# Four-tile phases from tile 4 to 24 in blocks of two, with VectorE adding half of GpSimd's tile pairs

## The chip, the cores and the metric

One Trainium2 chip runs the same program on 8 cores. Each core owns 512 of the 4096 nodes. The metric is device microseconds of the slowest core.

## The reference, cut to what matters

```python
# adj: 4096 x 4096 float32, x: 4096 x 256 float32
def gcn(x, A, W):
    dinv = (A.sum(axis=1) + 1) ** -0.5
    return relu(dinv[:, None] * (A + I) * dinv[None, :] @ x @ W)
x1 = layernorm(x + gcn(x, adj, L0_weight))
# second layer: attention over adj != 0 and a plain sum adj @ x1, each for a core's own rows
out = layernorm(x1 + layer1(x1, adj, ...))
```

Every core computes the whole first layer (all 4096 rows, since the second layer needs them all) and then the second layer for its own 512 rows.

## The kernel before, in words

A tile is 128 nodes, a chunk 512. The first layer is `agg[i] += block(i, t) @ sta(t)` for 8 chunks i of output rows and 32 tiles t of source nodes. `sta(t)` is x·W of tile t times `dinv` of its nodes, kept as a high and a low part (`sta_hi`, `sta_lo`). Each block of the adjacency is likewise split in a high part (`part_hi`, ScalarE, `high`) and a low part (`part_lo`, VectorE, `low`), and TensorE makes three products of a pair for each half of the features: 12 matmuls of 512 columns for a block of two tiles, 24 for one of four (`unit`).

The tiles are taken in phases (`PHASES`). In a phase the units run over the 8 chunks and, in each, over its groups of tiles; at the end of a chunk VectorE adds the two PSUM banks to `agg` (`keep`, L605; copies in the first phase, L603). Chunks use the bank pairs `bank_l` and `bank_a` in turn, so a chunk may begin when the chunk two before it has been kept. In phases of two tiles a chunk is one unit. The order on VectorE is: `low(u)`, at the last unit of a phase also `stationary_low` (one L631 for each tile of the next phase), then the keeps of units up to u-2. Third from the end of a phase it runs `degrees(k+1)`.

A phase can start only when its `dinv` are known, that is when the row sums of its tiles are complete. These come from two sides. ScalarE sums pieces of 1024 columns of the rows (`row_sum`, L843) from the phase's first tile to column 4096 (all columns while that tile is below 4). For the columns to the left, GpSimd adds the transposed blocks that pass by for the main product into `deg_left` (`left_sum`, L980, one addition of 512 columns for each tile of a "summed" unit), and TensorE sums those over partitions (`left_degrees`, L501, five units from the end). GpSimd also adds the identity to diagonal blocks (`diagonal`, L967) and computes `dinv` (`roots`, L989). Then ScalarE makes `sta_hi` and VectorE `sta_lo`. x·W itself is made by Y units (L517): four of two tiles ahead of everything, the others inside the phases.

All loads are issued in one fixed order by SyncE (`phase_steps`): a unit's block, then the row pieces that go with it. The row pieces of phase k+1 are spread over the units of phase k but the last three (`room = len(units) - AHEAD`). ScalarE works through its units and pieces in the same order. There are 6 places of two tiles for blocks (a place is free when `low` and, for a summed unit, GpSimd's sum are done) and 4 places for row pieces. From `PHASES[LAST]`, tiles 24 to 32, on, units are four tiles wide and the second layer is woven in.

After phase `SETUP - 1` VectorE makes `a_rep` (L716), and at the end of phase `SETUP` TensorE makes the score rows (L542), for which VectorE waits.

Of the kernel before, what the change touches and what calls it, by code (L numbers as in the profile page):

```python
# [36 lines left out]
EPS = 1e-5  # L37
SLOPE = 0.01

PHASES = [(0, 2), (2, 4), (4, 6), (6, 8), (8, 10), (10, 12), (12, 14), (14, 16), (16, 20), (20, 24), (24, 32)]  # L40
LAST = len(PHASES) - 1
FIRST_SUMMED = 1
LAG = 3
# [26 lines left out]

def groups(k):
    a, b = PHASES[k]
    return [(t, min(t + RT, b)) for t in range(a, b, RT)]


def row_pieces(k):
# [4 lines left out]

EARLY_Y = 4

XT_LOADS = [(0, 2, -2), (2, 8, -1), (8, 12, 3), (12, 16, 5), (16, 20, 6), (20, 24, 8), (24, 32, 9)]
SETUP = 6

X_LOADS = [(0, 8, 0), (8, 24, 3), (24, 32, 6)]

# [13 lines left out]
class Unit:  # L104
# [3 lines left out]
    def __init__(self, kind, k=None, i=None, g=None, c=None, b=None):  # L108
        self.kind, self.k, self.i, self.g, self.c, self.b = kind, k, i, g, c, b
        self.tiles = groups(k)[g] if kind == "L" else BATCHES[b][1:] if kind == "Y" else (RT * c, RT * c + RT)  # L110
        self.count = self.tiles[1] - self.tiles[0]
        self.width = self.count * (D if kind == "Y" else CHUNK)
        self.ends = kind == "L" and g == len(groups(k)) - 1
        self.diagonal = kind == "L" and self.tiles[0] // RT == i
        self.summed = kind == "L" and summed(k, i)


def plan():

    units = [Unit("Y", b=b) for k in range(EARLY_Y) for b in batches_of(k)]  # L120
    for k in range(LAST):
        of_phase = [Unit("L", k, i, g) for i in chunk_order(k) for g in range(len(groups(k)))]
        for m, b in enumerate(batches_of(k + 1) if k + 1 >= EARLY_Y else []):
            of_phase.insert(4 + 2 * m, Unit("Y", b=b))
        units += of_phase


    def own(i):
        last = [Unit(kind, c=c) for c in range(CHUNKS - LAG, CHUNKS) for kind, c in (("A", c), ("E", c - 1))]
        c = i - LAG  # L130
        if c < 0:
            return []
        now = ([Unit("E", c=c - 1)] if c else []) + [Unit("A", c=c)]
        return now if i < CHUNKS - 1 else now + last + [Unit("E", c=CHUNKS - 1)]

    for i in range(CHUNKS):
        units += [Unit("L", LAST, i, g) for g in range(len(groups(LAST)))]
        units += own(i)
    held = {}
    place = result = diagonals = sums = 0  # L140
    loads, holders = [0] * RAW, [None] * RAW
    part_place, part_holders = 0, [None] * PARTS
    for n, u in enumerate(units):
        u.n = n

        places = -(-u.width // (2 * CHUNK))
        part_place += part_place % places
        u.part_place = part_place % PARTS
        mine = slice(u.part_place, u.part_place + places)
        u.parts_before = max([old.n for old in part_holders[mine] if old], default=None)  # L150
        part_holders[mine] = [u] * places
        part_place += places
        if u.kind in "LA":
            place += place % places
            u.place = place % RAW
            mine = slice(u.place, u.place + places)
            u.before = [old for old in holders[mine] if old]
            holders[mine] = [u] * places
            loads[u.place] += 1
            u.load = loads[u.place]  # L160
            place += places
        if u.kind == "L":
            u.result = result

            u.bank = ("l" if result % 2 == 0 else "a") if u.k < LAST else LAST_BANKS[u.i]
            if u.g == 0:
                held[u.bank], u.after = result, held.get(u.bank)
            result += u.ends
            if u.diagonal:
                diagonals += 1  # L170
                u.diagonals = diagonals
            if u.summed:
                sums += 1
                u.sums = sums
    return units


# [49 lines left out]
def two_layers(nc, x, xt, rows, blocks, own, w0, w_sa, w_sat, a_cols, w_gc, b_gc, w_sum, w_self, b_ab, eye, out):  # L227
    with ExitStack() as ctx:
# [79 lines left out]
        deg_ready = sem("deg_ready")  # L308
        dinv_ready = sem("dinv_ready")
        stahi_ready, sta_ready = sem("stahi_ready"), sem("sta_ready")  # L310
        diagonal_done, sums_done = sem("diagonal_done"), sem("sums_done")
        hi_ready, lo_ready, unit_used = sem("hi_ready"), sem("lo_ready"), sem("unit_used")
        sums_ready = sem("sums_ready")
        kept = [sem("kept0"), sem("kept1")]
# [36 lines left out]
        def banks_of(u):  # L351
            if u.kind == "L":
                return {"l": bank_l, "a": bank_a, "e": bank_e}[u.bank]
            if u.kind == "Y" and u.n < START[0]:
                return [(bank_e + bank_t)[u.n]]
            return bank_a if u.kind == "A" else bank_e

        def sta_slot(u, t):
# [229 lines left out]
        def _(dve):  # L588
            def low(u):
                dve.wait_ge(hi_ready, u.n + 1)  # L590
                dve.tensor_tensor(part(part_lo, u), source(u), part(part_hi, u).bitcast(F32), ALU.subtract).then_inc(lo_ready, 1)  # L591

            def keep(u):
                banks = banks_of(u)
                if u.result % CHUNKS == 0:
                    dve.drain()
                for h in range(H):
                    if h == 0:
                        dve.wait_ge(sums_ready, u.result + 1)
                    else:  # L600
                        dve.wait_ge(unit_used, u.n + 1)
                    if u.k == 0:
                        dve.tensor_copy(agg[:, u.i, h, :], banks[h][:]).then_inc(kept[h], 1)  # L603
                    else:
                        dve.tensor_tensor(agg[:, u.i, h, :], banks[h][:], agg[:, u.i, h, :], ALU.add).then_inc(kept[h], 1)  # L605
# [89 lines left out]
                low(u)  # L695
            for u in UNITS[:START[0]]:
                dve.wait_ge(unit_used, u.n + 1)
                dve.tensor_copy(nodes[:, u.tiles[0]:u.tiles[1], :].rearrange("p t d -> p (t d)"),
                                banks_of(u)[0][:, 0:u.width]).then_inc(y_kept, 1)
            degrees(0)  # L700
            low(UNITS[START[0]])
            stationary_low(0)
            for k in range(LAST):
                units = UNITS[START[k]:START[k + 1]]
                for u in units:
                    if u.n > START[0]:
                        low(u)
                    if u.n == START[k + 1] - 1:
                        stationary_low(k + 1)
                    keep_upto(u.n - 2)  # L710
                    if u.n == START[k + 1] - AHEAD:
                        degrees(k + 1)
# [248 lines left out]
        def _(pool):  # L961
# [7 lines left out]

            def left_sum(u):  # L970
                raw_loaded(pool, u)
                first = max(0, PHASES[u.k][1] - RT * u.i) * P
                to = deg_left[:, u.i - FIRST_SUMMED, first:]
                tile = [raw_block(u)[:, t * CHUNK + first:(t + 1) * CHUNK] for t in range(u.count)]
                if u.k == 0:
                    terms = [(tile[0], tile[1])] + [(to, b) for b in tile[2:]]
                else:
                    terms = [(to, b) for b in tile]
                for n, (p, q) in enumerate(terms):
# [109 lines left out]
```

## Time and profile before

| | us |
|---|---|
| median of 3 runs | 577.86 (577.2 to 578.46) |
| the profiled execution | 576.86 |
| its span on the slowest core, core 7 | 575.0 |
| spans of the eight cores | 570.7 to 575.0 |
| TensorE busy | 502.9 (87%) |
| VectorE busy | 450.5 (78%) |
| ScalarE busy | 329.0 (57%) |
| GpSimd busy | 282.8 (49%) |

The span is from the first to the last instruction of one core; the execution's own time is 1.9 us longer. Busy shares are means over the whole span. Busy matmuls overlap one another, so the mean of one matmul (0.4 us) is more than the distance between two.

### The profile page before, as it was taken

The page shows a single profiled execution, that of the slowest core. Times are in us where ns is not written, and L with a number is a line of the kernel's source. Part 1 is how long each engine was busy: PE and PEld are TensorE (multiplying, and loading weights), DVE is VectorE, ACT ScalarE, POOL GpSimd, SP SyncE. Part 2 cuts the span into 40 slices and gives each one's busy share as a digit, 9 for nine tenths or more (in the row PEclk, how much of TensorE's full clock was granted, in tenths as well). Part 3 has the DMA queues.
Part 4 walks back from the last instruction along what each step waited for, and adds up shares of the span by engine and source line. Part 5 has one row for each costly group of instructions (what it writes and reads, how often), then busy time and mean ns, then how long its engine had stood idle before and what let it go on. Part 6 is the DMA issues. An engine that isn't in the chain of part 4 may idle for free.

```text
span 575.0 us, 6695 instructions; the slowest of 8 cores (570.7 to 575.0 us)
## 1 busy us (share of the span) xinstructions
PE 502.9 (87%) x2282; PEld 412.6 (72%) x2282; DVE 450.5 (78%) x627; ACT 329.0 (57%) x443; POOL 282.8 (49%) x214
## 2 busy tenths in 40 slices
PE   5169787889898989979999999999899998989894
PEld 4147665667687877858888888888688777867683
DVE  3136979797889999898676577569999998898835
ACT  4655756564846749464564366256777394856601
POOL 0114989899999978295253410035340725417001
PEclk9778999999999999999999999999999999999798
DMA  8999996999899999977699487974253372320000
GB/s 217 244 299 334 278 308 174 324 311 318 228 332 261 299 310 271 326 236 253 221 248 338 104 304 258 319 268 156 74 220 134 123 246 79 141 74 1 0 2 36
DMA packets 30530, 124.64 MB, mean 217 GB/s; under 512 B 4000, under 2 KB 5536, under 8 KB 24864
## 3 DMA queue, kind: packets, MB, share of 16 engines
q1 hardware_dynamic: 30496, 124.21, 68.3%
q8 instruction: 18, 0.29, 0.2%
q14 instruction: 16, 0.13, 0.1%
HBM read 123.67 MB, written 0.52 MB: 216 GB/s over the span
## 4 chain that ended last, share of the span: by engine, by line
PE 30%; POOLq 22%; issue 19%; DVE 10%; POOL 9%; DMA 5%; ACT 4%; DVEq 1%; SPq 0%; ACTq 0%
PE bank_a L489 13%; PE bank_l L489 13%; POOLq L984 11%; POOLq L982 9%; POOL deg_left L997 5%; DVE part_lo L591 4%; DMA pieces<-in_rows 4%; DVE agg L605 2%; DVE sta_lo L631 2%; PE bank_e L517 2%; DMA raw<-in_blocks 1%; POOL dinv L989 1%; ACT part_hi L858 1%; PE bank_e L489 1%; ACT pieces L900 1%
## 5 line engine op out<-in xcount | busy, mean ns | idle before, releaser
L591 DVE TENSOR_TENSOR part_lo<-raw,part_hi 128x1024 fp32r<-128x1024 f32 (+1 forms) x104 | 184.4, 1773 | 55.3 <-ACT part_hi L858 54.7
L858 ACT ACTIVATE part_hi<-raw 128x1024 fp32r<-128x1024 f32 (+1 forms) x104 | 143.6, 1387 | 113.5 <-POOL raw L967 31.1
L980 POOL TENSOR_TENSOR deg_left<-deg_left,raw 128x512 f32<-128x512 f32 (+1 forms) x100 | 176.9, 1769 | 20.7 <-DMA raw<-in_blocks 7.0
L489 PE MATMUL bank_l<-part_hi,sta_hi 128*128 128x512 f32 x288 | 116.2, 404 | 26.2 <-ACT sta_hi L865 12.5
L489 PE MATMUL bank_a<-part_hi,sta_hi 128*128 128x512 f32 x272 | 108.3, 398 | 26.6 <-DVE agg L605 17.1
L489 PE MATMUL bank_l<-part_hi,sta_lo 128*128 128x512 f32 x288 | 114.0, 397 | 0.0
L489 PE MATMUL bank_l<-part_lo,sta_hi 128*128 128x512 f32 x288 | 114.0, 396 | 0.0
L489 PE MATMUL bank_a<-part_lo,sta_hi 128*128 128x512 f32 x272 | 106.6, 392 | 0.0
L489 PE MATMUL bank_a<-part_hi,sta_lo 128*128 128x512 f32 x272 | 106.5, 392 | 0.0
L843 ACT ACTIVATE pieces<-pieces 128x1024 f32<-128x1024 f32 (+3 forms) x80 | 77.7, 971 | 32.3 <-DMA pieces<-in_rows 31.6
L997 POOL TENSOR_TENSOR deg_left<-deg_left,nodes 128x256 f32<-128x256 f32 x32 | 35.8, 1149 | 101.5 <-ACT deg_left L882 101.5
L489 PEld LDWEIGHTS bank_l<-part_hi,sta_hi 128*128 128x128 f32 x288 | 55.0, 191 | 40.8 <-DVE part_lo L591 13.0
L489 PEld LDWEIGHTS bank_a<-part_hi,sta_hi 128*128 128x128 f32 x272 | 51.6, 190 | 42.9 <-issue 25.7
L489 PEld LDWEIGHTS bank_l<-part_hi,sta_lo 128*128 128x128 f32 x288 | 55.1, 191 | 12.2 <-DVE sta_lo L631 0.3
L489 PEld LDWEIGHTS bank_l<-part_lo,sta_hi 128*128 128x128 f32 x288 | 55.1, 192 | 11.4 <-DVE part_lo L591 0.6
L605 DVE TENSOR_TENSOR agg<-bank_l,agg 128x512 f32<-128x512 f32 x84 | 54.4, 682 | 9.2 <-PE bank_l L489 8.0
L489 PEld LDWEIGHTS bank_a<-part_hi,sta_lo 128*128 128x128 f32 x272 | 51.5, 189 | 11.0
L489 PEld LDWEIGHTS bank_a<-part_lo,sta_hi 128*128 128x128 f32 x272 | 51.6, 190 | 10.3
L605 DVE TENSOR_TENSOR agg<-bank_a,agg 128x512 f32<-128x512 f32 x74 | 47.9, 680 | 3.2 <-PE bank_a L489 3.2
L989 POOL TENSOR_TENSOR dinv<-degp,half 128x2 f32<-128x2 f32 (+2 forms) x11 | 14.8, 1344 | 70.7 <-DVE degp L624 43.9
L489 PE MATMUL bank_e<-part_hi,sta_hi 128*128 128x512 f32 x80 | 33.0, 413 | 4.1 <-DVE part_lo L591 4.1
L631 DVE SCALAR_TENSOR_TENSOR sta_lo<-nodes,dinv,sta_hi 128x256 fp32r<-128x256 f32 x32 | 31.3, 1031 | 4.0 <-ACT sta_hi L865 4.0
(114 smaller groups left out, 598.3 us busy)
## 6 DMA issues: line engine op xcount, KB each, us to landing
pieces<-in_rows SPq DMA_DIRECT2D x66, 512.0 KB, 9.8
raw<-in_blocks SPq DMA_DIRECT2D x64, 512.0 KB, 9.7
raw<-in_blocks SPq DMA_DIRECT2D x32, 1024.0 KB, 7.2
raw<-in_own SPq DMA_DIRECT2D x8, 1024.0 KB, 5.1
pieces<-in_rows SPq DMA_DIRECT2D x8, 256.0 KB, 8.9
nodes<-in_xt SPq DMA_DIRECT2D x4, 512.0 KB, 8.7
nodes<-in_x SPq DMA_DIRECT2D x2, 1024.0 KB, 9.0
nodes<-in_x SPq DMA_DIRECT2D x1, 2048.0 KB, 15.5
```

Of the source, the lines that this page charges most:

```text
L489: ins = pe.matmul(banks[h][:], sta[:, s, h * P:(h + 1) * P], mov[:, cols], start=first and n == 0, stop=last and n == len(order) - 1)
L517: ins = pe.matmul(banks_of(u)[j // 2][:, (j % 2) * D:(j % 2 + 1) * D], sta[:, at], mov[:, h, :], start=h == 0 and m == 0, stop=h == H - 1 ...
L591: dve.tensor_tensor(part(part_lo, u), source(u), part(part_hi, u).bitcast(F32), ALU.subtract).then_inc(lo_ready, 1)
L605: dve.tensor_tensor(agg[:, u.i, h, :], banks[h][:], agg[:, u.i, h, :], ALU.add).then_inc(kept[h], 1)
L631: ins = dve.scalar_tensor_tensor(out=sta_lo[:, t % STA, :], in0=nodes[:, t, :], scalar=dinv[:, t:t + 1], in1=sta_hi[:, t % STA, :].bitcast ...
L843: act.activation(piece, piece, ACT.Copy, accum_out=deg_parts[:, st, w:w + 1]).then_inc(row_done, 1)
L858: act.activation(part(part_hi, u), source(u), ACT.Copy).then_inc(hi_ready, 1)
L980: ins = pool.tensor_tensor(to, p, q, ALU.add)
L982: pool.drain()
L984: pool.drain()
L989: pool.tensor_tensor(dinv[:, a:b], degp1[:, a:b], half[:, 0:b - a], ALU.pow).then_inc(dinv_ready, 1)
L997: pool.tensor_tensor(val[:, r, :], val[:, r, :], nodes[:, RT * c + r, :], ALU.add).then_inc(added, 1)
```

## The change

`PHASES` becomes `(0,2), (2,4), (4,8), (8,12), (12,16), (16,20), (20,24), (24,32)`: eight phases in place of eleven. In every phase but the last a unit is two tiles, so a chunk of a four-tile phase is two units. The blocks of tiles 4 to 16 stay 48 of two tiles, while the 16 of four tiles for tiles 16 to 24 become 32 of two. For a summed chunk VectorE adds the two tiles of the second unit in place (`fold`) right after `low`, and GpSimd then makes one addition for that unit. The Y units ahead of everything are three (two, two and four tiles) for the same eight tiles; those inside are four tiles wide. Loads of x, the setup steps and the Y units are renumbered to the new phases.

```diff
--- before.py
+++ after.py
@@ -37,7 +37,7 @@
 EPS = 1e-5
 SLOPE = 0.01
 
-PHASES = [(0, 2), (2, 4), (4, 6), (6, 8), (8, 10), (10, 12), (12, 14), (14, 16), (16, 20), (20, 24), (24, 32)]
+PHASES = [(0, 2), (2, 4), (4, 8), (8, 12), (12, 16), (16, 20), (20, 24), (24, 32)]
 LAST = len(PHASES) - 1
 FIRST_SUMMED = 1
 LAG = 3
@@ -70,7 +70,8 @@
 
 def groups(k):
     a, b = PHASES[k]
-    return [(t, min(t + RT, b)) for t in range(a, b, RT)]
+    step = RT if k == LAST else 2
+    return [(t, t + step) for t in range(a, b, step)]
 
 
 def row_pieces(k):
@@ -81,10 +82,10 @@
 
 
 
-EARLY_Y = 4
-
-XT_LOADS = [(0, 2, -2), (2, 8, -1), (8, 12, 3), (12, 16, 5), (16, 20, 6), (20, 24, 8), (24, 32, 9)]
-SETUP = 6
+EARLY_Y = 3
+
+XT_LOADS = [(0, 2, -2), (2, 8, -1), (8, 12, 2), (12, 16, 3), (16, 20, 4), (20, 24, 5), (24, 32, 6)]
+SETUP = 5
 
 X_LOADS = [(0, 8, 0), (8, 24, 3), (24, 32, 6)]
 
@@ -113,6 +114,7 @@
         self.ends = kind == "L" and g == len(groups(k)) - 1
         self.diagonal = kind == "L" and self.tiles[0] // RT == i
         self.summed = kind == "L" and summed(k, i)
+        self.folded = self.summed and g == 1
 
 
 def plan():
@@ -121,7 +123,7 @@
     for k in range(LAST):
         of_phase = [Unit("L", k, i, g) for i in chunk_order(k) for g in range(len(groups(k)))]
         for m, b in enumerate(batches_of(k + 1) if k + 1 >= EARLY_Y else []):
-            of_phase.insert(4 + 2 * m, Unit("Y", b=b))
+            of_phase.insert(8 + 4 * m, Unit("Y", b=b))
         units += of_phase
 
 
@@ -137,7 +139,7 @@
         units += [Unit("L", LAST, i, g) for g in range(len(groups(LAST)))]
         units += own(i)
     held = {}
-    place = result = diagonals = sums = 0
+    place = result = diagonals = sums = folds = 0
     loads, holders = [0] * RAW, [None] * RAW
     part_place, part_holders = 0, [None] * PARTS
     for n, u in enumerate(units):
@@ -172,6 +174,9 @@
             if u.summed:
                 sums += 1
                 u.sums = sums
+            if u.folded:
+                folds += 1
+                u.folds = folds
     return units
 
 
@@ -308,7 +313,7 @@
         deg_ready = sem("deg_ready")
         dinv_ready = sem("dinv_ready")
         stahi_ready, sta_ready = sem("stahi_ready"), sem("sta_ready")
-        diagonal_done, sums_done = sem("diagonal_done"), sem("sums_done")
+        diagonal_done, fold_done, sums_done = sem("diagonal_done"), sem("fold_done"), sem("sums_done")
         hi_ready, lo_ready, unit_used = sem("hi_ready"), sem("lo_ready"), sem("unit_used")
         sums_ready = sem("sums_ready")
         kept = [sem("kept0"), sem("kept1")]
@@ -352,7 +357,7 @@
             if u.kind == "L":
                 return {"l": bank_l, "a": bank_a, "e": bank_e}[u.bank]
             if u.kind == "Y" and u.n < START[0]:
-                return [(bank_e + bank_t)[u.n]]
+                return [bank_e[0:1], bank_e[1:2], bank_t][u.n]
             return bank_a if u.kind == "A" else bank_e
 
         def sta_slot(u, t):
@@ -590,6 +595,11 @@
                 dve.wait_ge(hi_ready, u.n + 1)
                 dve.tensor_tensor(part(part_lo, u), source(u), part(part_hi, u).bitcast(F32), ALU.subtract).then_inc(lo_ready, 1)
 
+            def fold(u):
+                tile = [raw_block(u)[:, t * CHUNK:(t + 1) * CHUNK] for t in range(2)]
+                dve.drain()
+                dve.tensor_tensor(tile[0], tile[0], tile[1], ALU.add).then_inc(fold_done, 1)
+
             def keep(u):
                 banks = banks_of(u)
                 if u.result % CHUNKS == 0:
@@ -695,8 +705,10 @@
                 low(u)
             for u in UNITS[:START[0]]:
                 dve.wait_ge(unit_used, u.n + 1)
-                dve.tensor_copy(nodes[:, u.tiles[0]:u.tiles[1], :].rearrange("p t d -> p (t d)"),
-                                banks_of(u)[0][:, 0:u.width]).then_inc(y_kept, 1)
+                t0, t1 = u.tiles
+                for j in range(0, t1 - t0, 2):
+                    ins = dve.tensor_copy(nodes[:, t0 + j:t0 + j + 2, :].rearrange("p t d -> p (t d)"), banks_of(u)[j // 2][:])
+                ins.then_inc(y_kept, 1)
             degrees(0)
             low(UNITS[START[0]])
             stationary_low(0)
@@ -705,6 +717,8 @@
                 for u in units:
                     if u.n > START[0]:
                         low(u)
+                    if u.folded:
+                        fold(u)
                     if u.n == START[k + 1] - 1:
                         stationary_low(k + 1)
                     keep_upto(u.n - 2)
@@ -969,11 +983,13 @@
 
             def left_sum(u):
                 raw_loaded(pool, u)
-                first = max(0, PHASES[u.k][1] - RT * u.i) * P
-                to = deg_left[:, u.i - FIRST_SUMMED, first:]
-                tile = [raw_block(u)[:, t * CHUNK + first:(t + 1) * CHUNK] for t in range(u.count)]
-                if u.k == 0:
-                    terms = [(tile[0], tile[1])] + [(to, b) for b in tile[2:]]
+                to = deg_left[:, u.i - FIRST_SUMMED, :]
+                tile = [raw_block(u)[:, t * CHUNK:(t + 1) * CHUNK] for t in range(u.count)]
+                if u.folded:
+                    pool.wait_ge(fold_done, u.folds)
+                    terms = [(to, tile[0])]
+                elif u.k == 0:
+                    terms = [(tile[0], tile[1])]
                 else:
                     terms = [(to, b) for b in tile]
                 for n, (p, q) in enumerate(terms):
```

## Rows read from the trace of the kernel before

**Rows 1.** Windows of the profiled core: start:end, length, then the columns named.

```profile
core 7: us, PE busy (x) PEld busy (x) DVE busy (x) ACT busy (x) POOL busy (x), PEclk, DMA share, GB/s
3.50:29.00 25.50, 9.34 (x49) 8.87 (x49) 6.98 (x11) 13.85 (x24) 1.96 (x2) 0.84 0.97 246
29.00:66.40 37.40, 28.13 (x96) 20.77 (x97) 23.97 (x28) 24.33 (x36) 17.03 (x13) 0.83 0.99 309
66.40:94.30 27.90, 23.32 (x102) 18.21 (x101) 23.34 (x29) 14.00 (x22) 24.63 (x19) 1.00 0.82 248
94.30:151.60 57.30, 47.76 (x212) 38.04 (x213) 48.79 (x59) 35.17 (x53) 51.53 (x34) 1.00 0.94 292
151.60:260.90 109.30, 101.05 (x473) 83.93 (x473) 102.29 (x127) 67.16 (x104) 87.43 (x54) 0.98 0.92 283
260.90:308.30 47.40, 47.40 (x226) 39.83 (x225) 36.83 (x33) 25.99 (x31) 17.73 (x13) 1.00 0.84 258
308.30:360.10 51.80, 51.39 (x258) 43.63 (x257) 32.52 (x36) 27.55 (x32) 14.54 (x9) 1.00 0.69 246
```

**Rows 2.** TensorE's waits for VectorE's additions: total us, times, longest.

```profile
PE bank_a L489 <- DVE agg L605: 17.1, 9, 4.1
```

**Rows 3.** Timeline of TensorE before two late units.

```profile
42.97 0.76 PE L489 MATMUL bank_l<-part_hi,sta_hi 128*128 128x512 f32 x1 [3.92 <-DVE agg L603]
...
47.80 0.63 PE L489 MATMUL bank_l<-part_hi,sta_lo 128*128 128x512 f32 x1
...
91.15 0.47 PE L489 MATMUL bank_a<-part_hi,sta_hi 128*128 128x512 f32 x1 [2.56 <-DVE agg L605]
```

**Rows 4.** Chain that ended last: start, duration, what (x instructions).

```profile
182.79 2.72 PE bank_l L489 x12
...
198.36 2.96 DVE nodes L716 x4
...
224.41 1.74 PE bank_t L542 x8
...
240.43 2.89 PE bank_e L517 x24
...
339.24 1.68 PE bank_t L501 x16
```

**Rows 5.** Groups by line and shape.

```profile
L980 POOL TENSOR_TENSOR deg_left<-deg_left,raw 128x512 f32<-128x512 f32 x94 | 171.7, 1827 | 19.8 <-DMA raw<-in_blocks 7.0 <-issue 5.4
...
L591 DVE TENSOR_TENSOR part_lo<-raw,part_hi 128x1024 fp32r<-128x1024 f32 x64 | 91.1, 1424 | 28.3 <-ACT part_hi L858 28.2
...
L605 DVE TENSOR_TENSOR agg<-bank_l,agg 128x512 f32<-128x512 f32 x84 | 54.4, 682 | 9.2 <-PE bank_l L489 8.0
...
L631 DVE SCALAR_TENSOR_TENSOR sta_lo<-nodes,dinv,sta_hi 128x256 fp32r<-128x256 f32 x32 | 31.3, 1031 | 4.0 <-ACT sta_hi L865 4.0
...
L980 POOL TENSOR_TENSOR deg_left<-raw 128x512 f32<-128x512 f32 x7 | 9.0, 1281 | 18.3 <-DMA raw<-in_blocks 17.8 <-DMA eye_sb<-in_eye 0.5
...
L591 DVE TENSOR_TENSOR part_lo<-nodes,part_hi 128x512 fp32r<-128x512 f32 x8 | 5.3, 685 | 3.1 <-ACT part_hi L858 3.1
```

**Rows 6.** ScalarE timeline in phase (2, 4): a row sum, the last one, the next conversion.

```profile
68.35 1.06 ACT L843 ACTIVATE pieces<-pieces 128x1024 f32<-128x1024 f32 x1 [1.74 <-DMA pieces<-in_rows]
...
77.62 0.63 ACT L843 ACTIVATE pieces<-pieces 128x512 f32<-128x512 f32 x1 [1.87 <-DMA pieces<-in_rows]
...
79.59 1.06 ACT L858 ACTIVATE part_hi<-raw 128x1024 fp32r<-128x1024 f32 x1 [1.24 <-DMA raw<-in_blocks]
```

**Rows 7.** VectorE timeline at the phase ends at 252 and 360 us.

```profile
249.99 5.78 DVE L631 SCALAR_TENSOR_TENSOR sta_lo<-nodes,dinv,sta_hi 128x256 fp32r<-128x256 f32 x4
...
342.35 0.16 DVE L624 TENSOR_TENSOR degp<-degp,bank_t 128x8 f32<-128x8 f32 x1
...
350.05 3.25 DVE L631 SCALAR_TENSOR_TENSOR sta_lo<-nodes,dinv,sta_hi 128x256 fp32r<-128x256 f32 x8 [0.89 <-ACT sta_hi L865]
...
354.42 2.28 DVE L591 TENSOR_TENSOR part_lo<-raw,part_hi 128x2048 fp32r<-128x2048 f32 x1
```

## Prediction

> **What bounds the kernel now.** I read the windows cut at the starts of the phases first. TensorE has little slack anywhere, but where the phases are two tiles wide it has some: from 94.3, where tile 4 begins, to 260.9, where tile 16 begins, it is busy 148.8 of 166.6 us, and in the two four-tile phases behind that it is busy 98.8 of 99.2 [rows 1]. In those two-tile stretches VectorE is busy 151.1 of 166.6 us and GpSimd 139.0, and the DMA engines are at a share of 0.92 to 0.94 [rows 1]. So four resources are nearly full together, and TensorE runs without a store of finished units. The list of waits says what ends last: VectorE's addition into agg, 17.1 us in nine waits for bank_a alone [rows 2]. The timeline shows where: the last unit of a phase needs the keep of the unit two before it, and that stands behind stationary_low on VectorE, as at 91.15 [rows 3].
>
> Before 94.3 it is another matter. From 29.0 to 66.4 the DMA share is 0.99 [rows 1]: the loads set the pace. In phase (2,4), from 66.4 to 94.3, they run until row sums and blocks are there (the last row sum at 77.6, the block after it at 79.6 [rows 6]), and TensorE is busy 23.3 of 27.9 [rows 1].
>
> **Price list.** A unit of two tiles takes TensorE 2.72 us, an inside Y unit of four tiles 2.89, the score rows 1.74, the left sums of the eight-tile phase 1.68 [rows 4]. The phase of tiles 16 to 20 ran full in 47.4 us: 8 x 5.44 + 2.9, and the remaining 1.0 is its left sums [rows 1, 4]. The one of tiles 20 to 24 needs 43.5 + 5.8 + 1.8 = 51.1, where 51.8 was taken [rows 1]. On VectorE a low of two tiles is 1.42, a keep 2 x 0.68, a stationary_low 1.03 a tile [rows 5].
>
> **The part that loses: phase (2,4).** It must now bring the row sums of four tiles, 16 pieces in place of 8, and all 16 are ordered between its first five units (4, 3, 3, 3, 3), because the last three units take none. A tile of the phase has 3584 columns, 1.84 MB; a block of two tiles for a chunk is 0.52 MB. In the order of before, three blocks and five pieces (3.93 MB) had landed at 68.35 [rows 6]. Five blocks and sixteen pieces are 9.96 MB, so 6.03 MB are still to come. The rate is between 246 GB/s, the start, where row pieces fill the queue, and 309, the stretch after it; I take 292, the rate of 94.3 to 151.6 [rows 1]. That is 20.7 us (19.5 to 24.5): last row sum at 89.0 in place of 77.6. The next block follows 2 us later, as before (77.62 to 79.59 [rows 6]): 91.0. From there to the last unit's first matmul it was 79.59 to 91.15, 11.6 us [rows 3, 6]: GpSimd's sum of that unit, the diagonal, dinv, the last conversion, stationary_low, a keep. All of it stays and two more tiles go through it. That is 2 x 1.03 on VectorE [rows 5] and about 1.9 for the wider dinv and sta_hi: from degp to sta_lo eight tiles took 7.7 us, 342.35 to 350.05 [rows 7], 0.96 a tile. So the last unit starts near 106.6. TensorE will then have idled some 7 us. After the 3.9 us idle before 42.97 the unit ran at the lower of the two clock levels (1.2 of 1.2 and 2.4 GHz), twelve matmuls in 5.3 us in place of 2.72; after the 2.56 before 91.15 none of this was seen and the window's clock is 1.00 [rows 1, 3]. So 2.7 to 5.3 for this unit, and tile 4 begins at 109.3 to 111.9. I take 110 against 94.3: 15.7 lost. ScalarE does not bound this: its 14.0 busy us of that window [rows 1] gain eight row sums of about 1.2 us.
>
> **The part that gains: tiles 4 to 24.** TensorE's work from there is 3 x 47.4 + (47.4 + 1.7 for the score rows, which now fall in phase (16,20)) + 51.1 = 242.4, call it 242.7 with the short ramps. Before it took 360.1 - 94.3 = 265.8. So 23 us of idle time are at stake. What removes them: a chunk is now 5.44 us of TensorE, and VectorE has to put into that 2 x 1.42 + 1.36 + fold = 4.2 + fold, where before 2.78 stood against 2.72. Over phase (4,8) that is 22.8 of low, 10.9 of keep, 4.1 of stationary_low, 1.2 + 0.3 of Y and degrees, and 6 folds. No row shows a fold. It is 512 columns of float32 with two SBUF operands, as the low of 512 columns at 0.69 with GpSimd idle; with GpSimd at work the low of 1024 averages 1.42, so at most 0.2 to 0.4 more, and I take 0.9; the upper bound is a whole addition of GpSimd more, 0.69 + 1.28 = 1.97 [rows 5]. Sum 44.7, under 47.4; the later phases have 5, 4, 3 and 2 folds. Before, the keeps of eleven phases were 176 PSUM halves, now 128: 48 x 0.68 = 33 us less, against 20 folds (18 us) and 16 lows more by their fixed part. GpSimd goes from 107 additions to 81. Its 26 x 1.83 = 48 us [rows 5] take it off the edge: in phase (4,8) 18 additions, 33 us of 47. It must wait for the fold, which stands right behind low and so costs it nothing that TensorE sees.
>
> The Trainium skill's page "SBUF — State Buffer" (section "SBUF: two separate sides") calls the port pair that VectorE and GpSimd share an exclusive lock: an operation of VectorE with two SBUF inputs and one of GpSimd that reads SBUF block one another for a whole instruction. The rows lean that way, since GpSimd's additions take 1.83 where the first seven, undisturbed, took 1.28 [rows 5]. If each fold paid in full, its price would be the upper bound above; this is the third rival.
>
> The DMA engines have to bring 15.2 MB in phase (4,8) (16 blocks, 12 pieces, x of four tiles) and 14.2 MB in (8,12). At 292 GB/s that is 52 and 49 us, above 47.4. But the loads run ahead while TensorE waits at 97 to 110: six places of blocks and four of pieces, up to 5 MB or 17 us. One piece goes with a unit now, not two, so fewer waits for a place. The loads end phase (8,12) at about 94.5 + 52 + 49 = 195, and TensorE, by the sum, at 205. Hidden, with little to spare.
>
> **What stays at the phase ends.** The left sums and the degrees are tied to units, and these are two tiles wide everywhere now. So from the left sums on TensorE has four units, 10.9 us, where at tiles 16 to 24 it had 21.8. In that time come dinv, sta_hi, stationary_low, a keep and the low of the next unit. Into the last phase this chain took 342.35 to 356.7 (350.05, 3.25, a keep, 354.42 and 2.28), 14.35 us [rows 7]: 3.5 us of stall, where before the four-tile units hid it. For four tiles it is half of 7.7, plus 4.1 (5.8 at worst, as at 249.99 [rows 7]), 1.3 and 1.3: 10.6 to 12.3, a stall of 0 to 1.4; I take 1 for three of them. At the fourth, into (16,20), the 3.0 us of a_rep [rows 4] stand ahead of the next low: 3 more than nothing. Sum 3 + 3 + 3.5 = 9.5.
>
> **Sum.** Tile 24 begins at 110 + 242.7 + 9.5 = 362.2 in place of 360.1. Behind it nothing is changed. So +2.1 us: 576.9 of the profiled execution becomes 579.0. That execution lies 1.0 under the median of the runs, so on the runs' scale 580.
>
> **Rivals.** What a measurement of this kernel can tell from no change is about 0.2%, 1.2 us.
>
> The first ends on the other side: the load of phase (2,4) costs less than the idle time it replaces. Its place is the queue between 68 and 91 and the chain behind it. With 309 GB/s (-1.2), the clock unharmed (-0.7), stationary_low at its undisturbed rate (-1.5) and no stall at the three ordinary phase ends (-3), tile 24 begins at 355.8, and the time is 573.5. The point that decides: tile 4 must begin before about 107 with the later stalls as reckoned. For it speaks that GpSimd is freed; against, that the DMA share is at 0.92 or above wherever it would have to help. 0.30.
>
> The second is a balance: both parts as reckoned, but off by 1 or 2 us to the good; 577 to 579. 0.17.
>
> The third: VectorE becomes the bound by the folds. At 1.97 each, phase (4,8) needs 51.1 on VectorE against 47.4, and (8,12) 49.2: 3.7 + 1.8 on top, 585.5. Against it speaks that low, with two SBUF inputs too, averages only 0.2 above its undisturbed length. 0.08.
>
> The forecast itself, slower by 1.2 to 8 us: 0.45. Its own range is 579 to 586. Together faster 0.30, same 0.17, slower 0.53. Low end: the first rival with 2 us more from the waits, 571.5. High end: the start at 246 GB/s (+3.8), sta_lo at 5.8 at each end (+3), on 580 with the half-clock unit (+1.9): 588.7.
>
> **What would show it.** In the changed profile: tile 4's first matmul near 110, ScalarE's last row sum of phase (2,4) near 89 with waits on DMA before each piece; from there TensorE above 95% busy to tile 24, its waits for agg nearly gone; GpSimd's additions 81; tile 16 begins near 256, before 260.9; a new wait of 3 to 4 us at the start of the last phase. The prediction is wrong if phase (2,4) lasts under 38 us, if folds take over 1.5 us, or if the loads hold TensorE in (4,8) and (8,12).

## The result: 2.1% slower, and the profile after

The changed kernel takes 590.0 us (median, 589.3 to 590.6) against 578.2; the ratio is 1.0206 (95% interval 1.0185 to 1.0227). Forecast were 580 us and a high end of 588.7. The sign was right, the size was not.

The slowest core of the profiled execution is core 6, span 587.7 us. Its windows, cut at the starts of the phases of tiles 2, 4, 8, 12, 16, 20 and 24 (start:end, length, then busy us by engine, clock, DMA share, GB/s):

```profile
core 6: us, PE busy (x) PEld busy (x) DVE busy (x) ACT busy (x) POOL busy (x), PEclk, DMA share, GB/s
68.00:111.30 43.30, 29.42 (x105) 22.29 (x104) 26.54 (x32) 25.93 (x42) 23.33 (x17) 0.84 0.99 299
111.30:161.40 50.10, 48.05 (x225) 39.62 (x223) 43.73 (x44) 31.39 (x46) 35.86 (x23) 1.00 0.88 273
161.40:211.40 50.00, 48.41 (x224) 39.55 (x225) 43.98 (x45) 30.21 (x47) 31.68 (x20) 1.00 0.92 280
211.40:260.20 48.80, 48.10 (x226) 39.72 (x225) 42.34 (x48) 29.87 (x41) 24.88 (x17) 1.00 0.93 287
260.20:310.60 50.40, 49.72 (x234) 41.15 (x233) 38.97 (x45) 24.61 (x37) 19.64 (x14) 1.00 0.61 193
310.60:371.10 60.50, 53.84 (x257) 44.36 (x256) 37.01 (x47) 33.19 (x43) 11.03 (x9) 0.97 0.79 260
371.10:587.70 216.60, 195.46 (x874) 159.47 (x874) 175.46 (x308) 117.50 (x142) 68.09 (x68) 0.97 0.36 125
```

Beside [rows 1]: phase (2,4) is 43.3 us where it was 27.9, with the DMA share at 0.99. Tiles 4 to 16 then take 148.9 in place of 166.6, TensorE busy 96 to 99%. The phase of tiles 20 to 24 takes 60.5 in place of 51.8, and TensorE is idle for 6.7 of them.

Cores differ, so I also took the start of each phase (first matmul of its first chunk) on all eight cores. Means in us, and the span:

| kernel | tile 2 | 4 | 8 | 12 | 16 | 20 | 24 | span |
|---|---|---|---|---|---|---|---|---|
| before | 67.4 | 94.1 | 150.4 | 201.9 | 259.8 | 307.2 | 358.6 | 572.7 |
| after | 66.6 | 108.8 | 159.5 | 209.5 | 258.2 | 308.6 | 367.3 | 583.5 |
| difference | -0.8 | +14.7 | +9.1 | +7.6 | -1.6 | +1.4 | +8.7 | +10.8 |

This is the whole story: 15 us lost before tile 4, all won back by tile 16, and 10 lost anew in tiles 16 to 24 (3 in the first four, 7 in the last four). The part behind tile 24 is 2 us longer. Each row is one execution. How far such a mean wanders is seen at tile 4: in this kernel and in experiments 1, 5, 6 and 7, whose code is the same up to there, it is 108.8, 109.6, 111.5, 111.4 and 111.0. The slowest core moved by more than the mean (12.7 against 10.8), since at tile 24 the cores now stand 360 to 371 us in, where they stood at 357 to 360.

**The first loss.** End of phase (2,4): ScalarE's last row sum, VectorE's degrees and stationary_low, TensorE's last unit.

```profile
90.98 0.61 ACT L857 ACTIVATE pieces<-pieces 128x512 f32<-128x512 f32 x1
...
97.43 1.06 ACT L872 ACTIVATE part_hi<-raw 128x1024 fp32r<-128x1024 f32 x1 [3.23 <-POOL raw L981]
```

```profile
95.56 0.16 DVE L634 TENSOR_TENSOR degp<-degp,bank_t 128x4 f32<-128x4 f32 x1
...
100.80 4.72 DVE L641 SCALAR_TENSOR_TENSOR sta_lo<-nodes,dinv,sta_hi 128x256 fp32r<-128x256 f32 x4
```

```profile
106.26 0.77 PE L494 MATMUL bank_a<-part_hi,sta_hi 128*128 128x512 f32 x1 [5.51 <-DVE agg L615]
...
107.25 0.63 PE L494 MATMUL bank_a<-part_hi,sta_lo 128*128 128x512 f32 x1
107.68 0.63 PE L494 MATMUL bank_a<-part_hi,sta_hi 128*128 128x512 f32 x1
```

The last row sum is at 91.0 (77.6 before [rows 6]), the last unit starts at 106.3 behind a keep that stands behind four stationary_low, 5.5 us idle. Its twelve matmuls are 0.43 us apart in place of 0.23: the lower clock level, as after the idle time at 42.97 [rows 3]. From the start of the phase to the last row sum it is 23.0 us (11.1 before), from there to the first matmul of tile 4 another 20.3 (16.7 before).

**The folds.** Groups by line and shape:

```profile
L996 POOL TENSOR_TENSOR deg_left<-deg_left,raw 128x512 f32<-128x512 f32 x74 | 125.8, 1700 | 67.1 <-DVE raw L601 42.6 <-DMA raw<-in_blocks 16.9 <-issue 3.9
...
L601 DVE TENSOR_TENSOR raw<-raw 128x512 f32<-128x512 f32 x20 | 24.9, 1247 | 1.9
```

20 folds at 1.25 in the mean; the timeline has eight at 0.69 to 0.78 (seven of them met no addition of GpSimd at all) and twelve at 1.60 to 1.62, each beside an addition already under way:

```profile
114.78 2.10 POOL L996 TENSOR_TENSOR deg_left<-deg_left,raw 128x512 f32<-128x512 f32 x1
115.81 1.61 DVE L601 TENSOR_TENSOR raw<-raw 128x512 f32<-128x512 f32 x1
162.56 0.69 DVE L601 TENSOR_TENSOR raw<-raw 128x512 f32<-128x512 f32 x1
```

The addition ends at 116.9, the fold 0.5 us later. GpSimd makes 74 + 7 additions and now waits 42.6 us for folds. TensorE's waits for the additions to `agg` on bank_a are down from 17.1 us [rows 2]:

```profile
PE bank_a L494 <- DVE agg L615: 7.9, 3, 5.5
```

**The second loss.** SyncE's issues from 290 to 312, its list of waits, ScalarE's next conversion, and TensorE behind it:

```profile
292.18 0.43 SPq L376 DMA_DIRECT2D pieces<-in_rows  x1
308.06 0.33 SPq L383 DMA_DIRECT2D nodes<-in_xt  x1
308.43 0.91 SPq L403 DMA_DIRECT2D raw<-in_blocks  x2
```

```profile
SPq L383 <- PE bank_t L547: 15.4, 1, 15.4
```

```profile
316.69 1.06 ACT L872 ACTIVATE part_hi<-raw 128x1024 fp32r<-128x1024 f32 x1 [10.72 <-DMA raw<-in_blocks]
```

```profile
319.13 0.65 PE L494 MATMUL bank_a<-part_hi,sta_hi 128*128 128x512 f32 x1 [2.93 <-DVE part_lo L596]
```

The x load of tiles 24 to 32 overwrites what the score rows are made of, so SyncE waits for rows_ready before it. The change put the score rows at the end of phase (16,20) and the load at the third unit of the next. SyncE, which runs ahead, came to it at about 292.6 and stood until 308.1. Everything behind it in the queue stood too: in the windows the DMA share is 0.61 for the whole phase. ScalarE then waited 10.7 us for a block.

### The profile page after: what moved, and what is told of

It reads as the page before. It is cut to its first block, busy times and chain, and to the rows that moved or that the text cites. A ratio compares the mean times of both kernels' runs of the same rounds, so it can differ in the third digit from the quotient of the medians.

```text
span 587.7 us, 6655 instructions; the slowest of 8 cores (576.0 to 587.7 us)
## 1 busy us (share of the span) xinstructions
PE 511.3 (87%) x2282; PEld 416.5 (71%) x2282; DVE 441.1 (75%) x606; ACT 332.3 (57%) x456; POOL 233.8 (40%) x185
## 4 chain that ended last, share of the span: by engine, by line
issue 23%; DVE 21%; PE 17%; POOLq 13%; POOL 9%; DMA 8%; ACT 5%; DVEq 3%; SPq 1%; ACTq 0%
DVE part_lo L596 10%; PE bank_a L494 7%; POOLq L1000 7%; DMA raw<-in_blocks 6%; PE bank_l L494 6%; POOL deg_left L1013 5%; POOLq L998 4%; DVE agg L615 3%; DVE raw L601 3%; DVE sta_lo L641 2%; DMA pieces<-in_rows 2%; DVEq L600 2%; POOL raw L981 2%; PE bank_e L522 1%; POOLq L1036 1%
## 5 line engine op out<-in xcount | busy, mean ns | idle before, releaser
L596 DVE TENSOR_TENSOR part_lo<-raw,part_hi 128x1024 fp32r<-128x1024 f32 (+1 forms) x120 | 190.4, 1605 | 70.7 <-ACT part_hi L872 70.3
L872 ACT ACTIVATE part_hi<-raw 128x1024 fp32r<-128x1024 f32 (+1 forms) x120 | 145.5, 1228 | 99.1 <-DMA raw<-in_blocks 49.0
L996 POOL TENSOR_TENSOR deg_left<-deg_left,raw 128x512 f32<-128x512 f32 x74 | 125.8, 1700 | 67.1 <-DVE raw L601 42.6
L494 PE MATMUL bank_a<-part_hi,sta_hi 128*128 128x512 f32 x272 | 110.2, 405 | 20.9 <-DVE part_lo L596 9.7
L494 PE MATMUL bank_a<-part_lo,sta_hi 128*128 128x512 f32 x272 | 108.1, 398 | 0.0
L857 ACT ACTIVATE pieces<-pieces 128x1024 f32<-128x1024 f32 (+1 forms) x80 | 79.1, 989 | 39.9 <-DMA pieces<-in_rows 39.3
L494 PEld LDWEIGHTS bank_l<-part_hi,sta_hi 128*128 128x128 f32 x288 | 55.5, 193 | 47.6 <-DVE part_lo L596 19.4
L494 PEld LDWEIGHTS bank_l<-part_lo,sta_hi 128*128 128x128 f32 x288 | 55.6, 194 | 11.4 <-DVE part_lo L596 0.7
L494 PEld LDWEIGHTS bank_a<-part_hi,sta_lo 128*128 128x128 f32 x272 | 52.3, 192 | 11.4
L1005 POOL TENSOR_TENSOR dinv<-degp,half 128x4 f32<-128x4 f32 (+2 forms) x8 | 12.7, 1590 | 102.9 <-DVE degp L634 75.4
L615 DVE TENSOR_TENSOR agg<-bank_l,agg 128x512 f32<-128x512 f32 x60 | 38.5, 681 | 6.1 <-PE bank_l L494 5.0
L615 DVE TENSOR_TENSOR agg<-bank_a,agg 128x512 f32<-128x512 f32 x50 | 32.4, 681 | 3.8 <-PE bank_a L494 3.8
L494 PE MATMUL bank_e<-part_hi,sta_lo 128*128 128x512 f32 x80 | 31.9, 398 | 0.0
## 6 DMA issues: line engine op xcount, KB each, us to landing
nodes<-in_x SPq DMA_DIRECT2D x2, 1024.0 KB, 11.1
```

What stands on the lines that cost most here:

```text
L494: ins = pe.matmul(banks[h][:], sta[:, s, h * P:(h + 1) * P], mov[:, cols], start=first and n == 0, stop=last and n == len(order) - 1)
L857: act.activation(piece, piece, ACT.Copy, accum_out=deg_parts[:, st, w:w + 1]).then_inc(row_done, 1)
L872: act.activation(part(part_hi, u), source(u), ACT.Copy).then_inc(hi_ready, 1)
L996: ins = pool.tensor_tensor(to, p, q, ALU.add)
L1005: pool.tensor_tensor(dinv[:, a:b], degp1[:, a:b], half[:, 0:b - a], ALU.pow).then_inc(dinv_ready, 1)
```

## The experiments

Means over cores are of phase starts, as in the table. The kernel before, measured beside each set of runs, took 577.6 to 579.3 us, so a difference in us between kernels of different sets is uncertain by about 1; the ratios are each to the kernel before in the same set. A kernel's phase is given on its slowest core unless a mean is named; on the mean the phase of tiles 20 to 24 is 51.4 before and 58.7 after.

**1. Score setup one phase earlier.**

```diff
-SETUP = 5
+SETUP = 4
```

> The changed kernel with the score setup one phase earlier (SETUP 4 in place of 5), so that SyncE finds rows_ready set when it comes to the x load of tiles 24 to 32. Theory queue: SyncE stood 15.4 us before that load (292 to 308) and every later block and piece stood behind it, so TensorE's phase of tiles 20 to 24 took 60.5 us for 51 us of work. Then that phase falls to 52 to 55 us and the time to 581 to 584 us. Rival theory stock: the phase is long because two-tile units leave too little finished work at its end; then the time stays within 2 us of 590 and the phase at about 60.

585.6 us, ratio to before 1.0128 (1.0110 to 1.0146). The phase of tiles 20 to 24, on its slowest core:

```profile
312.40:365.90 53.50, 51.33 (x258) 43.42 (x256) 37.33 (x45) 30.95 (x41) 12.10 (x9) 1.00 0.71 245
```

53.5 in place of 60.5 (mean 53.5 in place of 58.7), as the theory of the queue has it. SyncE issues the x load at 296.6 without a wait. But a_rep and the score rows now fall on (12,16), 2.5 us longer, so only 4.4 us come out at the end, a little less than the 6 to 9 expected.

**2. Half of the row bytes for tiles 4 to 8** (half of those columns is left out of the degrees).

```diff
-    return [(st, w, c, min(c + PIECE, N)) for ...]
+    pieces = [(st, w, c, min(c + PIECE, N)) for ...]
+    return [(st, w, c, (c + z) // 2) for st, w, c, z in pieces] if k == 2 else pieces
```

> The changed kernel, but the 16 row pieces of tiles 4 to 8 are loaded and summed over half of their columns each (3.7 MB less; half of those columns is left out of the degrees). Number and order of pieces stay. Theory load: phase (2,4) waits for the bytes; tile 4 then begins 10 to 13 us earlier than at 111.3, near 99, and the time falls to 577 to 581. Rival theory order: what costs is that sixteen pieces stand between five units on ScalarE and in four places; then tile 4 begins after 106 and the time stays above 585.

581.2 us, 1.0054 (1.0039 to 1.0069), 8.8 less than the changed kernel and just above the theory's 577 to 581; tile 4 begins at 102.2, 9.1 earlier, where 10 to 13 was expected. Phase (2,4):

```profile
68.20:102.20 34.00, 24.94 (x105) 19.80 (x104) 25.77 (x31) 19.48 (x37) 22.31 (x15) 0.95 0.95 284
```

34.0 us in place of 43.3. The bytes it loads are those of the kernel before, whose phase took 27.9. So of the 15 us about 9 are bytes (3.7 MB at 299 GB/s would be 12) and about 6 are not. The last row sum divides them: it comes 23.0 us into the phase in the changed kernel, 13.8 here and 11.1 before. So 9.2 go with the halved pieces, 2.7 are paid before the last row sum though the bytes are the old ones, and the last 3.5 are the longer chain behind it with its idle time and clock. The edit halves ScalarE's sums along with the loads, but in the changed kernel ScalarE waited for DMA before eight of the pieces, 9.1 us in all, so the bytes set the pace there. That the 2.7 come from more pieces ahead of the same blocks is argued, not shown.

**3. Two-tile phases up to tile 8.**

```diff
-PHASES = [(0, 2), (2, 4), (4, 8), (8, 12), ...]
+PHASES = [(0, 2), (2, 4), (4, 6), (6, 8), (8, 12), ...]
```

(Not shown: the setup, the x loads and the Y units are renumbered to match, and the Y units ahead of everything are four again.)

> The changed kernel with tiles 4 to 8 in two phases of two tiles again (four-tile phases with folds from tile 8 on; score setup stays in the phase of tiles 16 to 20). By theory load the 15 to 17 us lost before tile 4 come back, and what the narrow phases cost in tiles 4 to 8 (57.3 us for 47 us of work before) is paid again: tile 8 begins near 151.6 as before in place of 161.4, and the time is 580 to 582, the wait of SyncE for the score rows still in it. Rival: four-tile phases bring nothing of their own; then the time is 586 or more.

585.3 us, 1.0123 (1.0108 to 1.0139), neither forecast met: 3 us above the one, just under the other. In the means tile 4 begins at 93.3, tile 6 at 122.6, both as before, but phase (6,8) takes 34.6 in place of 28.0, since it now carries the row pieces of four tiles. The price of widening is paid at the last narrow phase, wherever that stands: 15 at (2,4), 7 at (6,8). Tile 16 begins at 254.0, 5.8 earlier than before; the next two phases, with SyncE's wait (15.1 us) in them, are 3.0 and 7.7 us longer than before and take that back and more.

**4. The late score setup in the kernel before.**

```diff
-SETUP = 6
+SETUP = 8
```

> The kernel before with the one edit that its score setup moves to the phase of tiles 16 to 20 (SETUP 8 in place of 6), as the change places it. Theory queue: SyncE now meets the unset rows_ready at the x load of tiles 24 to 32, and the same wait costs here too, 4 to 9 us: 582 to 587. Less than in the changed kernel is possible, since the four-tile units hold more finished work. Rival theory stock: nothing changes, 577 to 579.

578.4 us, 1.0008 (0.9991 to 1.0025): no change. Yet SyncE waits nearly as long:

```profile
SPq L378 <- PE bank_t L542: 12.6, 1, 12.6
```

```profile
308.80:361.60 52.80, 51.37 (x257) 43.51 (x256) 35.24 (x37) 27.55 (x32) 12.37 (x9) 1.00 0.72 256
```

12.6 us of wait, and the phase takes 52.8 in place of 51.8 (mean 52.0 in place of 51.4). The wait alone is nearly harmless. What the rival called stock is part of the cause. The unchanged total says less than the phase does: a_rep and the score rows left the narrow phases too, tile 16 begins 2.5 us earlier in the mean, and phase (16,20) is 1.8 longer.

**5. No folds.**

```diff
-        self.folded = self.summed and g == 1
+        self.folded = False
```

> The changed kernel without the folds: GpSimd makes both additions of every summed unit, 101 in all, VectorE none. Theory hidden: the folds (1.25 us each, 24.9 us in all) lie in VectorE's slack and GpSimd has room for 20 additions more, so the time stays within 2 us of 590. Rival theory lock: VectorE held by the folds is what keeps the four-tile phases at 50 us in place of 47.4; then they fall to 48 and the time to about 582. A third outcome, slower by 5 or more, would say that GpSimd alone can't keep up and the fold is what makes the phases of four tiles run at 50.

604.5 us, 1.0446 (1.0428 to 1.0464): 14.5 slower than with the folds, the third outcome. Two of its phases, (4,8) and (12,16):

```profile
110.90:166.40 55.50, 47.99 (x226) 39.63 (x224) 41.15 (x38) 32.59 (x48) 46.89 (x32) 0.99 0.88 273
216.70:274.30 57.60, 50.73 (x225) 41.83 (x225) 42.66 (x44) 32.94 (x47) 37.60 (x26) 0.94 0.83 252
```

GpSimd is busy 46.9 of 55.5 us in the first. In both TensorE also runs part of the time at the lower clock, for little in the first. In the mean tiles 4 to 16 take 159.5 us, with the folds 149.4, before 165.7. So the fold is worth more than half of what the wide phases win, and whatever it costs VectorE is less than that: the rival of a VectorE bound by folds falls.

**6. Four-tile units again from tile 16 on.**

```diff
-    step = RT if k == LAST else 2
+    step = RT if a >= 16 else 2
```

(Not shown: in those phases the Y units are put at half the distance, since there are half as many units.)

> The changed kernel with units of four tiles again in the phases (16,20) and (20,24); all else, the late score setup too, stays. Theory narrow: SyncE's wait costs because the x load stands behind two units of the phase, which hold 5.4 us of TensorE's work when they are narrow and 10.9 when they are wide, and the left sums stand four units from the end. Then the phase of tiles 20 to 24 falls from 60.5 to 52 or 53 us, SyncE still waits 12 to 15 us, and the time is 580 to 583. Rival: the wait itself costs, wide or narrow; then 586 or more.

588.1 us, 1.0161 (1.0138 to 1.0185). The phase it was aimed at:

```profile
317.50:371.40 53.90, 51.45 (x258) 43.55 (x257) 35.23 (x37) 27.32 (x32) 12.36 (x9) 1.00 0.78 250
```

53.9 in place of 60.5, with SyncE still waiting 12.7 us: the theory of narrow units holds for the place. The total misses the forecast by 5 us, since (12,16) grew from 48.8 to 53.0 (mean over cores) and (16,20) from 50.4 to 51.4. On its core 5 TensorE idles 4.0 us before the first wide unit, while VectorE is busy without a pause (10.5 of 10.5 us, 255.0 to 265.5); the low of that unit stands behind a_rep:

```profile
260.24 2.98 DVE L730 TENSOR_SCALAR nodes<-ones,a_sb 128x128 f32<-128x128 f32 x4
...
265.52 0.77 PE L494 MATMUL bank_l<-part_hi,sta_hi 128*128 128x512 f32 x1 [4.03 <-issue]
```

In the changed kernel the same a_rep stands at 257.00:

```profile
257.00 0.86 DVE L730 TENSOR_SCALAR nodes<-ones,a_sb 128x128 f32<-128x128 f32 x4
```

It takes 0.86 us there and 2.98 here, three stationary_low 1.26 there and 3.35 here: GpSimd is busy 9.3 of those 10.5 us here, there 4.3 of the last 10.2 of the phase. The low of the first wide unit, about 2.3 us in place of 1.2, comes on top.

**7. The x load two units later.**

```diff
-                    if what == "unit" and step.n == START[k] + 2:
+                    if what == "unit" and step.n == START[k] + (4 if k == LAST - 1 else 2):
                         load_xt(k)
```

> The changed kernel with one edit: in the phase of tiles 20 to 24 the x load of tiles 24 to 32 is issued at its fifth unit in place of its third. Theory narrow: SyncE now has 10.9 us of TensorE's work issued before it waits for the score rows, as with wide units; the phase falls to 54 or 55 us and the time to 583 to 585. Rival: the phase is long because of the end of it (four narrow units behind the left sums); then under 2 us change.

586.5 us, 1.0137 (1.0118 to 1.0155).

```profile
SPq L383 <- PE bank_t L547: 11.7, 1, 11.7
```

```profile
313.20:367.80 54.60, 51.94 (x257) 43.24 (x256) 38.97 (x47) 30.36 (x39) 12.10 (x9) 1.00 0.87 254
```

54.6 in place of 60.5, as expected, while the total is 2 us above the expectation. In the mean over cores the phase shortens by 4.1 us (58.7 to 54.6), not 5.9, and the kernel before took 1.1 us more beside this set than beside the result. Experiments 4, 6 and 7 say the same in three ways: what counts is how much of TensorE's work is issued ahead of the waiting load, 5.4 us or 10.9.

**8. Tile 8 and wide units together.**

> Two-tile phases up to tile 8, four-tile phases with folds for tiles 8 to 16, units of four tiles from tile 16 on as before; score setup in the phase of tiles 16 to 20. If the parts add up: tile 16 near 256 as with tile 8 alone (before 260.9), then 49 and 53 us as in the kernel before with the late setup: tile 24 at 358, the time 575 to 577, 1 to 3 under the kernel before. If the widening costs more than it gives wherever it stands: 579 or more.

583.6 us, 1.0080 (1.0064 to 1.0096). Tile 16 begins at 260.2 in the mean, not 256: phase (12,16) takes 53.6 in place of 48.8, as in experiment 6 for the first wide unit. The parts did not add up.

**9 and 10. The keep ahead of stationary_low,** in the kernel before, and in the changed one together with the later x load.

```diff
+                    keep_upto(u.n - 2)
                     if u.n == START[k + 1] - 1:
                         stationary_low(k + 1)
-                    keep_upto(u.n - 2)
```

> The kernel before, with one line moved on VectorE: at the last unit of a phase the keep of the unit two before goes ahead of stationary_low. Theory order: in two-tile phases the last unit waits for that keep (waits of 1.6 to 4.1 us before the last units at 63.7, 91.2, 120.9, 148.8, 174.4 and 256.5), so it can run during stationary_low, and the next phase starts about 1 us earlier each time: 5 to 9 us in all, 569 to 573. Rival theory bound: VectorE, GpSimd and the loads are full there, so what one wait gives back the next takes; then 576 to 579.

> The changed kernel with the x load at the fifth unit and the same line moved. In four-tile phases the last unit doesn't wait for a keep, so only phase boundaries at tiles 2 and 4 can gain: the unit before tile 4 that waited 5.5 us runs during stationary_low, 3 to 5 us, from 586.5 to 582 or 583. In the later phases stationary_low starts up to 1.3 us later: up to 1 us lost at each of five. Rival: no gain where the loads set the pace, 586 to 588.

In the kernel before: 582.7 us, 1.0084 (1.0066 to 1.0103), slower, outside both forecasts. Up to tile 8 it gains 1.0 us in the mean; tiles 10 to 14 lose 4.4. Its window of phase (12,14) shows one reason, beside 26.1 us and a clock of 1.00 before:

```profile
205.90:234.90 29.00, 28.45 (x121) 23.38 (x121) 24.28 (x33) 14.87 (x25) 16.72 (x11) 0.90 0.78 233
```

TensorE is busy nearly throughout but at a mean clock of 0.90. The idle time ahead of it stands right before the window:

```profile
205.92 0.76 PE L489 MATMUL bank_l<-part_hi,sta_hi 128*128 128x512 f32 x1 [3.80 <-DVE agg L605]
```

The wait for an addition to `agg` is 3.8 to 4.0 us on all eight cores, where it was 2.1 to 2.3, and with it the granted clock falls on all eight, where it fell on one of eight before.

In the changed kernel: 580.7 us, 1.0054 (1.0039 to 1.0069), 5.8 less than with the later load alone; by the ratios, each to the kernel before beside it, it is 4.8, inside the 3 to 5 expected. Tile 4 begins at 105.7 in the mean (111.0 with the later load alone), of which 3.4 are there at tile 2 already; the later phases lose nothing.

**11 and 12. The repairs together, and the order in four phases alone.** The first has two-tile phases up to tile 8, the later x load and the keep first; the second is the kernel before with the keep first in its first four phases.

> The three repairs together: two-tile phases up to tile 8, four-tile phases with folds from there, the x load at the fifth unit of the phase of tiles 20 to 24, and the keep ahead of stationary_low. If they add up from the means over cores: tile 20 at 304 as with tile 8 alone (before 307), the next phase 53.5, 1 to 2 us from the order: tile 24 at 356 to 357 against 358.6 before, and the part behind it 1.5 us longer. 575 to 578, even with the kernel before or just under it. If they don't add, 580 or more.

> The kernel before with the keep ahead of stationary_low in the first four phases alone, up to tile 8. With the order moved everywhere, tile 8 began 1.0 us earlier in the mean over cores and all the loss came behind tile 10. If those parts are independent, 576 to 578 against 577.6, a gain of up to 1 us. If the loss belongs to the narrow phases as such, 578 to 580.

577.4 us, 0.9989 (0.9976 to 1.0002): even with the kernel before, 12.6 under the changed one. Tile 20 begins at 302.6 and tile 24 at 356.1 in the mean, 2.5 earlier than before; the span is 571.7 (572.7), 1.0 less. And 578.5 us, 1.0018 (1.0003 to 1.0033) for the second: the microsecond gained at tile 8 (149.4) is gone at tile 10 (176.3 against 175.8), and tile 16 is 1.5 late; differences of one microsecond are within what such means wander. No version tried is faster than the kernel before by more than can be told.

## Why the prediction was wrong

- **Phase (2,4): right.** Last row sum forecast 89.0, measured 91.0; last unit 106.6, measured 106.3; tile 4 at 110, measured 111.3. The clock fell as feared, and the last unit took 5.0 us where 3.4 had been put in. The sum put 11.4 on the row sums and 4 on the wider chain; experiment 2 gives 9.2 + 2.7 and 3.5, so it had the two parts about right, but only 9 of the 15 us are bytes, and it did not name the order of pieces as a cost. It was also counted from the kernel before's times: core 6 began this phase 1.6 us later (68.0), which is most of the 2.0 at the last row sum.
- **Tiles 4 to 16: right in size, in part by luck.** Forecast 3 x 47.4 and 5 of stalls, 147.2; measured 148.9. But (4,8) and (8,12) took 50.1 and 50.0 where 48.4 was forecast, and (12,16) 48.8 where 50.4 was: the 3 us put in for a_rep did not come, since it ran beside no addition of GpSimd and took 0.86 (shown under experiment 6). The idle time went as said: waits for agg fell from 17.1 us [rows 2] on bank_a to 7.9. Folds were priced at 0.9 and cost 1.25, hidden. The page "SBUF — State Buffer" of the Trainium skill (section "SBUF: two separate sides") says that of the two operations the one that starts first keeps the shared ports for its whole instruction and the other is blocked. The trace agrees: a blocked fold ends 0.5 us behind the addition that was under way, and pays 0.9 us, the rest of that addition. The third rival took a whole addition, 1.28, for every fold, and did not come.
- **Tiles 20 to 24: this step failed.** The term was 51.1 + 3.5 = 54.6 us for the phase; it measured 60.5. The prediction moved the score rows to phase (16,20) as 1.7 us of TensorE's work, and put the wait that goes with them at nothing, without a reason. It counted what SyncE has to bring and never asked what SyncE has to wait for: the x load of tiles 24 to 32 stands behind rows_ready, the change moved rows_ready from 226 us to 308 and left the load where SyncE reaches it at 292. That is 5.9 of the 10.6 us that the forecast (+2.1) lacks of the measured +12.7 on the spans. Experiments 1, 6 and 7 each take 6 to 7 us off this phase on the slowest core, 4 to 7 in the mean. By experiments 4, 6 and 7 the wait costs this much only with 5.4 us of TensorE's work issued ahead of it.
- **The last stall was a little high.** 3.5 forecast into the last phase, 2.2 measured (within the 60.5 above); the wider dinv took 2.56 in place of 3.63.
- **Behind tile 24: forecast unchanged, measured 1.7 longer** (216.6 against 214.9; 2.0 in the mean). In the kernels with narrow units before tile 24 it is 215.1 to 216.5, in those with wide ones 213.8 to 214.2, so it goes with the narrow units. At tile 24 TensorE has idled 2.2 us, and on six of the eight cores its granted clock falls within 2 us of that start, on none in the kernel before. On core 6 it falls only at 408, behind another 2.2 us idle, which makes 0.96 over the first 40 us. Why the one follows from the other is not shown.
- **The rest** is 1.3 at tile 4 and 1.7 in tiles 4 to 16.

The high end of 588.7 was made of three mishaps that I could price. A wait in the issue queue was not among them. Of the signs given, folds over 1.5 us came for twelve of twenty, yet not in the mean (1.25), and TensorE stayed above 95% busy to tile 20 only.

## What to carry to other kernels

When phases are renumbered, go through each wait of the engine that issues the loads, and ask when it was satisfied before and when it will be now; one load behind a late semaphore holds every load behind it. Whether that costs depends on the work issued ahead of it: put such a load behind enough units, counted in microseconds and not in units. And wider phases don't remove the work of preparing a phase, they draw it forward into the last narrow one: do it where the loads have slack.

## What was not expected of the hardware

- After 5.5 us idle (experiment 2, at 97.9, and the changed kernel, at 106.3) TensorE ran at the lower clock level for the next seven and eleven matmuls. After 2.6 us [rows 3] it did not; but on core 6 of the changed kernel, after 2.5 us at 76.1, it did so from the fourth matmul on. The length of the idle time alone does not tell.
- A fold of 512 columns takes 0.69 to 0.78 or 1.60 to 1.62 us and nothing between; stationary_low, 1.03 a tile before [rows 5], is 0.64 at the ends of the four-tile phases: the first of four takes 1.35 beside an addition of GpSimd, the other three, with none beside them, 0.47 each.
- The pow of eight columns took 3.63 us in the one kernel and 2.56 in the other.
